# Ternary product of a hybrid conv/attention kernel: tokens become the stationary operand, and its rows go straight from PSUM to the residual

**Trace summary.** The page is one execution under the profiler, slowest core; times in us unless marked ns, Lnnn a source line. Parts: engine busy times, 40 slices in busy tenths (PEclk is TensorE's granted clock), DMA queues, the critical chain, the costliest instruction groups (busy, mean ns, idle before and its releaser), DMA issues.

```text
span 2555.9 us, 54000 instructions
## 1 busy us (share of the span) xinstructions
PE 2275.5 (89%) x21540; PEld 1762.1 (69%) x21540; DVE 1834.8 (72%) x4601; ACT 1445.0 (57%) x3347; POOL 575.6 (23%) x931
## 2 busy tenths in 40 slices
PE   1557999999999999999999999999999999999988
PEld 0345777777777777777777777777777777776756
DVE  5776678767777876876787677777768767767654
ACT  3654655556565555656565565656556555655634
POOL 0111222222122222212222221222223122222202
PEclk9658898998999899898999989998998989999979
DMA  4310000000000000000000000000000000000000
GB/s 161 123 37 10 20 20 11 11 20 20 20 20 20 11 10 20 20 20 20 20 11 11 20 20 20 20 19 11 11 20 20 20 20 19 11 4 9 1 10 10
DMA packets 83114, 57.47 MB, mean 22 GB/s; under 512 B 67888, under 2 KB 67888, under 8 KB 80944
## 3 DMA queue, kind: packets, MB, share of 16 engines
q1 hardware_dynamic: 82864, 54.02, 7.5%
HBM read 35.14 MB, written 18.87 MB: 21 GB/s over the span
## 4 chain that ended last, share of the span: by engine, by line
PE 65%; DVE 23%; ACT 8%; issue 2%; DMA 1%; POOL 0%; SPq 0%; ACTq 0%; DVEq 0%; POOLq 0%
PE banks L500 39%; PE banks L584 3%; PE banks L553 3%; PE banks L568 3%; PE banks L595 3%; PE banks L599 3%; PE banks L511 3%; PE banks L652 2%; PE banks L574 2%; PE banks L545 2%; DVE qT_b L1374 2%; PE banks L520 2%; DVE ln_stats_a L1194 1%; DVE qT_b L1382 1%; ACT work_a L974 1%
## 5 line engine op out<-in xcount | busy, mean ns | idle before, releaser
L500 PE MATMUL banks<-region_b,hi_w 128*128 128x288 f16 x2048 | 400.9, 296 | 0.0
L900 POOL TENSOR_TENSOR region_b<-qT_b,region_b 128x288 f16<-128x288 f32 x256 | 195.5, 770 | 603.7 <-ACT region_b L1117 603.7
L500 PE MATMUL banks<-region_b,lo_w 128*128 128x288 f16 x1024 | 302.6, 296 | 0.0
L500 PE MATMUL banks<-xT_hi_b,hi_w 128*128 128x288 f16 x1024 | 297.9, 291 | 1.0 <-DVE xT_lo_b L1223 1.0
L500 PE MATMUL banks<-xT_lo_b,hi_w 128*128 128x288 f16 x1024 | 297.6, 291 | 0.0
L500 PE MATMUL banks<-xT_hi_b,lo_w 128*128 128x288 f16 x1024 | 297.0, 290 | 0.0
L500 PEld LDWEIGHTS banks<-region_b,hi_w 128*128 128x128 f16 x2048 | 208.1, 103 | 56.8
L1098 ACT ACTIVATE h_steps<-banks,descale 128x288 int16<-128x288 f32 x256 | 127.1, 496 | 139.2 <-PE banks L500 139.2
L1269 DVE TENSOR_REDUCE row_max_b<-banks 72x16 f32<-72x576 f32 x128 | 95.9, 749 | 137.8 <-PE banks L553 133.4
L838 POOL TENSOR_TENSOR work_a<-kvT_a,pair 128x288 f32<-128x288 f32 x128 | 88.8, 699 | 382.0 <-PE banks L584 225.3
L1111 ACT ACTIVATE qT_b<-qT_b 128x288 f32<-128x288 f32 x256 | 111.7, 436 | 105.4 <-DVE qT_b L1374 105.4
(11 more groups left out here) (296 smaller groups left out, 6544.9 us busy)
## 6 DMA issues: line engine op xcount, KB each, us to landing
kvT_a<-conv_out SPq DMA_DIRECT2D x64, 144.0 KB, 3.4
out_tokens<-region_b SPq DMA_DIRECT2D x16, 576.0 KB, 3.7
after_attention_a<-in_x SPq DMA_DIRECT2D x13, 576.0 KB, 3.7
conv_out<-after_attention_a SPq DMA_DIRECT2D x13, 576.0 KB, 2.9
region_b<-in_w SPq DMA_DIRECT2D x6, 1024.0 KB, 4.7
region_b<-in_q SPq DMA_DIRECT2D x2, 1024.0 KB, 5.2
lo_w<-in_o SPq DMA_DIRECT2D x2, 1024.0 KB, 9.3
lo_w<-in_w SPq DMA_DIRECT2D x2, 1024.0 KB, 4.8
```

The costliest lines, as they stand in the source:

```text
L500: r = mm(dst, wp[:, c, cols], xp[:, c, :], start=(c == 0 and k == 0), stop=(c == chunks - 1 and k == 2))
L900: pool.tensor_tensor(al[:, g, :], hs[:, g % FB, :], ah[:, g, :], ALU.subtract).then_inc(al_ok.sem, 1)
```

**Old kernel.**

| | before |
|---|---|
| median of 3 runs | 2554.2 us (2553.57 to 2554.92) |
| profiled execution, own time | 2557.64 us |
| its span in the profile | 2555.9 us |
| PE (TensorE matmul) busy | 2275.5 us, 89% |
| DVE (VectorE) busy | 1834.8 us, 72% |
| ACT (ScalarE) busy | 1445.0 us, 57% |
| PE's share of the chain that ended last | 65% |
| DVE's and ACT's share of that chain | 23%, 8% |
| mean granted TensorE clock | 0.91 |

**Task.**

```python
t = t + _L2_ffn_ref(_ln_t(t), L2_ffn_weight)
...
w_scale = jnp.maximum(jnp.mean(jnp.abs(weight)), 1e-06)
w_quant = jnp.clip(_ste_round(weight / w_scale), -1.0, 1.0)
a_scale = jnp.clip(jnp.max(jnp.abs(x), axis=-1, keepdims=True), 1e-08, None)
x_quant = jnp.clip(_ste_round(x * (Q_MAX / a_scale)), -Q_MAX, Q_MAX)
y = jnp.einsum('bsi,oi->bso', x_quant, w_quant)
y = y * (w_scale * (a_scale / Q_MAX))
```

**Patch.** The product is made 3 times 4 matmuls (96 tokens stationary, 512 output channels moving) in place of 4 times 4 (128 output channels stationary, 288 tokens moving); its result stands as rows in three banks. ScalarE's four copies and TensorE's twelve transposes of this layer are gone, and the weights' scale is multiplied into the three columns of row peaks by one more VectorE instruction. The numbers of steps (`yield`) of the threads stay as they were.

```diff
-        ln_chain = {n: sig(f"ln_chain_{n}", 2 + (4 if n == 1 else 0)) for n in ("in", 1, 3)}
+        ln_chain = {n: sig(f"ln_chain_{n}", 2 + (5 if n == 1 else 0)) for n in ("in", 1, 3)}
...
-                    for o in range(KC):
-                        b = take(i, ("y", 1, o), y_ok[1], o + 1)
+                    for t in range(NT):
+                        b = take(i, ("yT", 1, t), res_ok[1], t + 1)
                         for c in range(KC):
-                            r = mm(banks[:, b, 0:T], tern[:, c, o * P:(o + 1) * P], sa.xh[:, c, :],
+                            r = mm(banks[0:TT, b, 0:C], sa.xh[:, c, t * TT:(t + 1) * TT], tern[:, c, :],
                                    start=(c == 0), stop=(c == KC - 1))
-                        r.then_inc(y_mm[1].sem, 1)
-                    yield
-                    back_to_rows(i, 1)
+                        r.then_inc(yT_mm[1].sem, 1)
+                    yield
                     yield
...
-                    for o in range(KC):
-                        leave_one(i, 1, o, tsc[:, 2:3], None)
...
                         ch.link(dve, i, v.reciprocal(ainv[:, :], amax[:, :]))
+                        if i == 0:
+
+                            dve.wait_ge(w_scale, 5)
+                        ch.mark(v.tensor_scalar(amax[:, :], amax[:, :], tsc[0:TT, 2:3], None, ALU.mult))
                         ch.link(dve, i, v.tensor_scalar(ainv[:, :], ainv[:, :], 127.0, None, ALU.mult))
```

**After the run.** The kernel now needs 0.97% less time.

The changed kernel took 2531.57 us (median of 5 runs, 2529.15 to 2532.26) against 2554.58 us for the kernel before on the same chip; the ratio of the runs is 0.9903, 95% interval 0.9889 to 0.9916 (the two medians alone give 0.9910). The time fell by some 23 us, 2.5 times the sum that was predicted. The two profiled executions differ by 25.4 us (spans 2555.9 and 2530.5 us). The first parts of the page of after: busy times (share of the span) with instructions, and the chain that ended last by engine.

The account below looks back on a forecast made before the run. TensorE was taken to bound the kernel where the change acts: -1.31 us (transposes) + 0.65 (product) + 0.1 (VectorE instruction) = -0.55 us a group, some 9 us over sixteen groups; forecast 2545 us, range 2537 to 2553.

Parts of the forecast that it names:

- the sum that was predicted: Whole kernel: a net -0.55 us per loop group, some 9 us over sixteen groups, ending at 2545 us.
- TensorE bounds the kernel there, and the transposes lie on the chain: From product through feed-forward block and twelve transposes the chain stays on TensorE; removing the transposes saves 1.31 us a group.
- ScalarE's four copies lie beside the chain: Beside the chain at the transposes: removing ScalarE's four copies was said to buy little.
- The product costs 4.45 us in place of 3.81: Ternary product in a loop group: twelve matmuls of 512 columns replace sixteen of 288, 0.65 us more than before.
- nine matmuls low and three high: Inside the new product: the clock comes back 3.8 us in, as before, giving about 4.45 us.
- the prediction's own prices: By columns, a new 512-column matmul costs 0.423 us at the low clock level and 0.218 at the high one.
- The extra VectorE instruction costs 0.1 us: On the chain ahead of the product: estimated 0.1 us a group; a neighbour of the same shape took 0.17.
- a net 0.55 us in each of sixteen groups gives some 9 us: Per loop group: -1.31 + 0.65 + 0.1 = -0.55 us; sixteen groups give some 9 us.
- A shift of the banks might add waits: Slower side: shifted PSUM bank rotation adds half a microsecond's wait a group; with an all-low-clock product, about 2563 us.

**Why the prediction was right in its direction and wrong in its size.**

The main cause of the measured gain of 23 us is the clock of TensorE, moved by TensorE's own time: the change takes about half a microsecond a group off TensorE ahead of a wait for VectorE, TensorE then goes on before the clock falls where, in every second group of the loop, it had gone on after, and the low-clock stretch that follows lasts 10.2 us and not 17.1. Such long stretches occurred 8 times in the trace before and 2 times after, and each makes a group 3.05 us longer. With nothing but half of the transposes left out, the kernel before took 2533.96 us on a chip where it took 2559.16 unchanged, with 2 long stretches; with three matmuls a group put into the changed kernel, it took 2563.46 us with 10. Over six kernels with 15 such waits each, all 23 groups in which TensorE went on at least 0.08 us behind the fall had the long stretch, and 66 of the 67 others the short one.

Point by point:

- *TensorE bounds the kernel there, and the transposes lie on the chain, so TensorE time saved there moves the end.* Right as to the place: from the start of the product to the end of the next transposes a loop group went from 9.37 to 8.73 us. The end moved too, but not by that amount: with half of the transposes left out the kernel before took 0.9900 of its time, as much as the whole change (0.9903), by way of the clock.
- *ScalarE's four copies lie beside the chain.* Right: with four copies put back the changed kernel took 2529.28 us, 0.9882 of the time before.
- *The product costs 4.45 us in place of 3.81, since the clock returns where it had returned, 3.8 us into it: nine matmuls low and three high.* The number came out, 4.48 us, but partly by luck. A mean clock of 0.55 over 3.80 us is 3.4 us at the low level and not 3.8, and after it is 3.4 us again; by the prediction's own prices that would be eight matmuls low and four high, 4.26 us. Against that, twelve of the new matmuls take 2.79 us at full clock, as in the last two groups after, where the prices by columns give 2.6.
- *The extra VectorE instruction costs 0.1 us.* About right: it puts its successor off by 0.14 us, and with it the direct saving is about 0.5 us a group, where 0.55 was forecast.
- *So a net 0.55 us in each of sixteen groups gives some 9 us.* This step failed: the time fell by 23 us. It multiplied the saving at the product by the number of groups, as if the rest of a group kept its length. The clock's return was worked out inside the product alone; the low stretch some 82 us later, whose length goes with when TensorE resumes against the clock's fall, was left out. It cost 3.05 us in 8 of 14 spaces between groups before, and in 1 after: 21.4 us. The clue stood in the trace before, where spaces of 150.0 and 146.95 us follow each other by turns though all of these groups do the same work.
- *And the direct saving itself did not arrive whole.* In groups with equal stretches the space between products fell from 146.95 to 146.8 us, about 0.15 of the 0.5 us. TensorE's wait for VectorE's probabilities in the attention grew from 4.6 to 14.0 us in all, 0.6 us a group. What holds equal rounds to that length was not tested.
- *A shift of the banks might add waits.* It didn't matter: turned on by four more banks, the changed kernel took 0.9910 of the time before, within the interval of the change (0.9889 to 0.9916).

Which groups fall on which side is shown by the traces of six kernels and two opposite edits. Why a stretch lasts 17.1 us when TensorE comes back late, and the one group of after that had a long stretch though TensorE had gone on 0.43 us ahead, stay open. So does one result that had been expected otherwise: with matmuls of no use put into TensorE's wait, the kernel before took 2536.71 us and the changed one 2511.54, still 25.2 us apart, where 3 to 9 us were expected if the long stretches were all that the change had shortened. Neither has long stretches then; the changed one has 88 us less of low clock, but no run tested whether that makes the gap.

**What to carry to other kernels.**

Where equal rounds of a loop take turns between two lengths, look at the granted clock in each before pricing a change: a saving of half a microsecond can be worth three in a round, or a cost of as much can cost three, by where it puts TensorE's wait against the fall of the clock. Multiply a saving by the number of rounds only if the low-clock stretches stay as they were, and give the range room for one such step per round. An arrangement like this is fragile: 0.64 us of added matmuls a group took back more than all that the change had gained.

**What the runs showed of the hardware that had not been expected.**

The clock fell around a wait of TensorE of only 2.04 us. In the trace before, TensorE was busy for 8.04 of the 10.3 us up to the fall at 1172.86 us, most of that wait included (us, busy of PE, PEld, DVE, ACT, POOL, clock, DMA):

```profile
1162.60:1172.90 10.30, 8.04 (x140) 6.63 (x129) 9.80 (x25) 4.93 (x10) 4.09 (x6) 1.00 0.01 2
```

The clock then stayed at 0.50 for 10.2 or 17.1 us, with TensorE busy for 9.08 to 9.88 of the first 10.2 us and, in the long case, for all of the next 6.8, in the groups shown above. Which of the two it was went with less than a tenth of a microsecond: of the groups nearest the line, TensorE 0.076 us behind the fall had the short stretch and 0.082 us behind it the long one. The Trainium skill, page "TensorE: Matmul & The Clock Gate", section "Part 1: The HAM clock gate (the "warmup" mystery)", says that the gate keeps its own time and doesn't start afresh with the kernel. The falls here agree: against the end of the same 2.04 us wait they came from 1.07 us ahead of it to 2.08 us behind it in the kernels before and after, while in the loop they stood 146.77 or 150.19 us apart.

Matmuls without any use, put into that wait, made the kernel before faster by 24 us.
